# Expert down weights split in the mixer, and expert rows gated and written token by token

## The edit

1. In the mixer each of the 32 experts' down weights is loaded, split into high and low parts (ScalarE copies, VectorE subtracts, two experts per group), and both parts are stored to an array in HBM, with two sets of two buffers. The rows of x are loaded four groups ahead.
2. In attention the list of slots gets three numbers for each slot: the token, the row of the result that this pick of the token has, and its gate. The array that is cleared there is now one of 4 rows for each token.
3. In the expert stage the down weights come as two parts; the splitting there is gone. VectorE multiplies the item's result by the gate, and GpSimd writes it by indirect DMA to the rows of its tokens. The sync engine's loads stand in another order. The hidden tile lies in PSUM, and transposes and down products have one bank each instead of two.
4. In the combine stage a plain DMA brings the 4 rows of each token, GpSimd adds them and x, and the down product of a group is made after the up product of the next.

```diff
+                def load_rows(g):
+                    sp.wait_ge(x_in, DMA + 16 * g)
+                    apart(sp, k.past_sp)
+                    sp.dma_start(grouped(rows(k.x, g)),
+                                 dram["x"].rearrange("b t d -> t b d")[:, bass.ds(g * TG, TG), :]).then_inc(x_in, 16)
+
+                def load_down(g, a, i):
+                    sp.dma_start(down_raw[a][i][:],
+                                 experts[:, bass.ds(2 * g + i, 1), :, :].rearrange("p a c n -> p (a c) n"))\
+                      .then_inc(raw_in[a][i], 16)
+
+                def keep_down(g, a, i):
+                    sp.dma_start(parts[:, bass.ds(2 * g + i, 1), :],
+                                 down[a][i][:].bitcast(F32).rearrange("p h c n -> p (h c n)")[:, None, :])\
+                      .then_inc(kept[a][i], 16)
+
+                def period(g, a, n):
+                    for i in range(2):
+                        sp.wait_ge(low_rdy, ONE + 2 * g + i + 1)
+                        apart(sp, k.past_sp)
+                        if not isinstance(g, int) or g + 2 < NG:
+                            load_down(g + 2, a, i)
+                        keep_down(g, a, i)
+                    if not isinstance(g, int) or g + AHEAD < NG:
+                        load_rows(g + AHEAD)
+
+                load_rows(0)
                 for n in "kvro":
                     sp.dma_start(w[n][:], dram["w" + n].rearrange("(c p) n -> p c n", p=P)).then_inc(w_in, 16)
-
-                with sp.Fori(1, NG) as g:
-                    sp.wait_ge(x_in, DMA + 16 * g)
-                    sp.dma_start(grouped(rows(k.x, g)),
-                                 dram["x"].rearrange("b t d -> t b d")[:, bass.ds(g * TG, TG), :]).then_inc(x_in, 16)
-
+                for g in range(1, AHEAD):
+                    load_rows(g)
+                for g in range(2):
+                    for i in range(2):
+                        load_down(g, g, i)
+                period(0, 0, 0)
+                period(1, 1, 0)
+                with sp.Fori(1, (NG - AHEAD) // 2) as n:
+                    period(2 * n, 0, n)
+                    period(2 * n + 1, 1, n)
...
+                def down_high(g, a, n, i):
+                    act.wait_ge(raw_in[a][i], DMA + 16 * (n + 1))
+                    if at_least(g, 2):
+                        act.wait_ge(kept[a][i], DMA + 16 * n)
+                    act.activation(down[a][i][:, 0], down_raw[a][i][:], ACT.Copy).then_inc(high_rdy, 1)
+
+                def period(g, a, n):
                     keys(g, 0)
                     gate(g, 0)
                     if more(g):
                         norm_in(g + 1)
+                    down_high(g, a, n, 0)
                     keys(g, 1)
                     if at_least(g, 2):
                         norm_out(g - 2)
                     gate(g, 1)
+                    down_high(g, a, n, 1)
...
+                def down_low(g, a, i):
+                    dve.wait_ge(high_rdy, ONE + 2 * g + i + 1)
+                    dve.tensor_tensor(down[a][i][:, 1], down_raw[a][i][:], down[a][i][:, 0].bitcast(F32), ALU.subtract)\
+                       .then_inc(low_rdy, 1)
+
+                def period(g, a, n):
+                    if at_least(g, 1):
+                        down_low(g - 1, 1 - a, 1)
                     if at_least(g, 2):
                         residual(g - 2, 1)
                     if more(g):
...
                     if at_least(g, 1):
                         residual(g - 1, 0)
                     keyed(g, 1)
+                    down_low(g, a, 0)
                     summed(g, 1)
...
-                    sp.dma_start(k.out_d[bass.ds(g * FILLED, FILLED), :].rearrange("(p n) d -> p n d", p=P),
-                                 zero[:, None, :].to_broadcast([P, FILLED // P, D])).then_inc(filled, 16)
+                    sp.dma_start(k.part_d[bass.ds(g * GW * K, GW * K), :].rearrange("(p n) d -> p n d", p=P),
+                                 zero[:, None, :].to_broadcast([P, GW * K // P, D])).then_inc(filled, 16)
...
-                                k.tok[:, j:j + 1], None, bounds_check=SLOTS - 1, oob_is_err=False)\
+                                entry[:, j, q, :], None, bounds_check=SLOTS - 1, oob_is_err=False)\
                                 .then_inc(scattered, 16)
...
                 def load_down(w, a):
                     e = expert(w)
                     if at_least(w, 2):
-                        sp.wait_ge(dl_rdy, ONE + HC * (w - 1))
-                    sp.dma_start(raw_d[a][:], one(down_d, e)).then_inc(d_in[a], 16)
-
-                def store(w, a):
+                        sp.wait_ge(d_done, ONE + NP * (w - 1))
+                    sp.dma_start(wd_in[a][:].rearrange("p h c n -> p (h c n)")[:, None, :],
+                                 down_d[:, bass.ds(e, 1), :]).then_inc(d_in[a], 16)
+
+                def load_dest(w, a, i):
+
                     start = slots(w)
-                    sp.wait_ge(out_rdy, OUT + NP * (w + 1))
-                    sp.dma_start(k.out_d[bass.ds(start, SETW), :].rearrange("(p n) d -> p n d", n=TI), out[a][:])\
-                        .then_inc(stored[a], 16)
-
-                def item(w, a):
+                    if at_least(i, 1):
+                        sp.wait_ge(put[a], 16 * TI * i)
+                        apart(sp, k.past_sp)
+                    sp.dma_start(dest[a][:], k.slot_tok[bass.ds(start, SETW), :].rearrange("(p n) a -> p n a", n=TI))\
+                        .then_inc(dest_in[a], 16)
+
+                def item(w, a, i):
+
+                    load_gate(w + 2, a)
+                    load_dest(w - 1, 1 - a, i - 1 + a)
+                    load_up(w + 2, a)
                     load_tok(w + 2, a)
-                    load_up(w + 2, a)
-                    load_down(w + 1, 1 - a)
-                    if at_least(w, 1):
-                        store(w - 1, 1 - a)
+                    load_down(w, a)
...
+                def put_rows(w, a):
+                    pool.wait_ge(out_rdy, OUT + TI * (w + 1))
+                    apart(pool, k.past_pool)
+                    for n in range(TI):
+                        pool.indirect_dma_start(k.part_d, bass.IndirectOffsetOnAxis(ap=dest[a][:, n, 1:2], axis=0),
+                                                out[a][:, n, :], None).then_inc(put[a], 16)
+
+                def item(w, a, i):
+                    gather(w + 2, a, i + 1)
                     if at_least(w, 2):
-                        pool.wait_ge(d_done, ONE + NP * (w - 1))
-                    for m in range(HC):
-                        pool.wait_ge(dh_rdy, ONE + HC * w + m + 1)
-                        pool.tensor_tensor(wd[par][1][:, m, :], raw_d[par][:, m, :], wd[par][0][:, m, :].bitcast(F32),
-                                           ALU.subtract).then_inc(dl_rdy, 1)
+                        put_rows(w - 2, a)
...
-                def down_high(w, par, i):
-                    act.wait_ge(d_in[par], DMA + 16 * (i + 1))
-                    if at_least(w, 2):
-                        act.wait_ge(d_done, ONE + NP * (w - 1))
-                    for m in range(HC):
-                        act.activation(wd[par][0][:, m, :], raw_d[par][:, m, :], ACT.Copy).then_inc(dh_rdy, 1)
...
-                def copied(w, a, i):
-                    if at_least(i, 1):
-                        dve.wait_ge(stored[a], DMA + 16 * i)
-                    for h in range(NP):
-                        dve.wait_ge(d_done, ONE + NP * w + h + 1)
-                        dve.tensor_copy(out[a][:, 2 * h:2 * h + 2, :],
-                                        bank_d[a][0:RT, :].rearrange("p (t d) -> p t d", t=2)).then_inc(out_rdy, 1)
+                def gated(w, a, i):
+
+                    dve.wait_ge(dest_in[a], DMA + 16 * (i + 1))
+                    gate = dest[a][:].bitcast(F32)
+                    for n in range(TI):
+                        if n % 2 == 0:
+                            dve.wait_ge(d_done, ONE + NP * w + n // 2 + 1)
+                        dve.tensor_scalar(out[a][:, n, :], bank_d[0:RT, (n % 2) * D:(n % 2 + 1) * D],
+                                          gate[:, n, 2:3], None, ALU.mult).then_inc(out_rdy, 1)
...
+                def fetch_part(g, a):
+                    sp.dma_start(part[a][:].rearrange("p t q d -> p t (q d)"),
+                                 part_rows[:, bass.ds(g * TG, TG), :]).then_inc(part_in[a], 16)
...
+                def group(g, a, i):
+                    if at_least(g, 2):
+                        store(g - 2, a)
+                    if not isinstance(g, int) or g + 2 < NG:
+                        sp.wait_ge(acc_rdy, ONE + 4 * (g + 1))
+                        apart(sp, k.past_sp)
+                        fetch(g + 2, a)
+                        fetch_part(g + 2, a)
...
-                def fetch(g, i, a, first=False):
-                    if not first:
-                        pool.wait_ge(row_in[a], 16 * TG * K * i)
```

(133 more changed lines are left out.)

369 lines of the change are left out of this document (170 added, 199 removed).

## The computation

```python
x = layernorm(x + mixer(x))                   # k, v, r, running sum of k*v, out
x = layernorm(x + xattn(x, context))          # 8 heads of 64, context of 192 columns
# the third part, x: 8192 tokens
shared  = silu(x @ sg) * (x @ su) @ sd        # hidden size 512
gates, experts = softmax(top_4(scores within the best 4 of 8 groups))
pos  = running count of the tokens of each expert;  keep = pos < 1280
buf[expert, pos] = x[token]
out_e = silu(buf @ wg) * (buf @ wu) @ wd      # for each of the 32 experts
routed[token] = sum over the 4 picks of out_e[expert, pos] * gate * keep
x = layernorm(x + shared + routed)
```

## Where the time went without the edit

| what | before |
| --- | --- |
| median of 3 runs | 2512.62 us |
| the profiled execution | 2521.22 us |
| its span | 2519.4 us |
| TensorE matmul busy | 2080.1 us (83%) |
| VectorE busy | 1621.3 us (64%) |
| ScalarE busy | 1241.3 us (49%) |
| GpSimd busy | 1357.7 us (54%) |
| moved by DMA | 319.52 MB, mean 127 GB/s |

### One profiled run, no edit

The page is one execution under the profiler, slowest core; times in us unless marked ns, Lnnn a source line. Parts: engine busy times, 40 slices in busy tenths (PEclk is TensorE's granted clock), DMA queues, the critical chain, the costliest instruction groups (busy, mean ns, idle before and its releaser), DMA issues. The chain is left out here.

```text
span 2519.4 us, 52254 instructions
## 1 busy us (share of the span) xinstructions
PE 2080.1 (83%) x14104; PEld 1794.9 (71%) x14104; DVE 1621.3 (64%) x3992; ACT 1241.3 (49%) x3483; POOL 1357.7 (54%) x1664
## 2 busy tenths in 40 slices
PE   6999599999999997149999999999996576656764
PEld 3555477777777775149999999999996465545653
DVE  4666467777777776337777777777775255554455
ACT  3555365555555554037777777777774111111111
POOL 3666323666667665545555555555553544445553
PEclk9999799999999998569999999999998787777886
DMA  4100031332424231036666666666665323223332
GB/s 137 58 0 0 11 110 60 81 96 58 117 58 117 59 108 51 9 121 241 230 241 231 242 231 238 232 232 239 233 233 167 121 88 94 81 87 100 100 96 63
DMA packets 241877, 319.52 MB, mean 127 GB/s; under 512 B 38649, under 2 KB 162337, under 8 KB 241826
## 3 DMA queue, kind: packets, MB, share of 16 engines
q1 hardware_dynamic: 212322, 260.55, 31.2%
q0 software_dynamic: 29504, 58.37, 7.7%
HBM read 235.70 MB, written 83.14 MB: 127 GB/s over the span
## 5 line engine op out<-in xcount | busy, mean ns | idle before, releaser
L1436 POOL DMA_INDIRECT e_xg<-x_rows,e_tok x188 | 199.4, 1061 | 340.7 <-DMA e_tok<-slot_token 185.4
L1021 POOL DMA_INDIRECT slot_token<-tok,a_slot_i x256 | 271.0, 1059 | 168.0 <-issue 90.6
L1721 POOL DMA_INDIRECT f_row<-expert_rows,f_idx x256 | 250.8, 980 | 90.2 <-issue 77.9
L1614 DVE TENSOR_TENSOR e_hid<-e_sg,e_u 128x256 f32<-128x256 f32 x368 | 155.2, 422 | 135.1 <-PE e_u L1289 106.8
L1812 ACT ACTIVATE f_sg<-f_g 128x512 f32<-128x512 f32 x64 | 38.2, 596 | 391.4 <-remote 170.2
L1564 ACT ACTIVATE e_sg<-e_g 128x256 f32<-128x256 f32 x368 | 141.2, 384 | 179.6 <-PE e_g L1289 178.5
L1289 PE MATMUL f_d<-f_wdh,f_hth 128*128 128x256 f32 x256 | 89.8, 351 | 137.3 <-DVE f_htl L1841 136.3
L891 ACT ACTIVATE a_prob<-a_s,a_ntop 128x128 f32<-128x128 f32 x512 | 179.8, 385 | 1.7 <-DVE a_ntop L1227 0.5
L1882 DVE TENSOR_TENSOR f_hid<-f_sg,f_u 128x512 f32<-128x512 f32 x64 | 43.9, 686 | 201.8 <-issue 127.2
L1289 PEld LDWEIGHTS f_d<-f_wdh,f_hth 128*128 128x128 f32 x256 | 64.5, 252 | 141.7 <-DVE f_htl L1841 95.3
L1445 POOL TENSOR_TENSOR e_wd1l<-e_raw_d,e_wd1h 128x256 fp32r<-128x256 f32 x184 | 130.4, 742 | 35.9 <-ACT e_wd1h L1543 35.8
(11 more groups left out here) (287 smaller groups left out, 7801.8 us busy)
## 6 DMA issues: line engine op xcount, KB each, us to landing
e_raw_g<-in_eg SPq DMA_DIRECT2D x94, 512.0 KB
e_raw_u<-in_eu SPq DMA_DIRECT2D x94, 512.0 KB
e_raw_d<-in_ed SPq DMA_DIRECT2D x93, 512.0 KB, 4.9
expert_rows<-a_zero SPq DMA_DIRECT2D x16, 2560.0 KB
expert_rows<-e_out SPq DMA_DIRECT2D x92, 256.0 KB, 2.1
x<-in_x SPq DMA_DIRECT2D x16, 512.0 KB, 3.3
x_rows<-x SPq DMA_DIRECT2D x16, 512.0 KB
f_xs<-x_rows SPq DMA_DIRECT2D x16, 512.0 KB
```

Source lines behind the costliest of these rows:

```text
L1021: pool.indirect_dma_start(k.slot_tok, bass.IndirectOffsetOnAxis(ap=slot_i[:, j, q:q + 1], axis=0), k.tok[:, j:j + 1], None, bounds_check=S ...
L1436: pool.indirect_dma_start(xg[a][:, n, :], None, k.x2_d, bass.IndirectOffsetOnAxis(ap=tok[a][:, n:n + 1], axis=0))\
L1614: dve.tensor_tensor(hid[m % 2][:], sg[m % 2][:], bank_u[m % 2][:, 0:SETW], ALU.mult)\
L1721: pool.indirect_dma_start(row[a][:, j, q, :], None, k.out_d[0:SLOTS, :], bass.IndirectOffsetOnAxis(ap=idx[a][:, j, q:q + 1], axis=0))\
```

## Measured

The edit cost 3.8% of the run time.

| | before | after |
| --- | --- | --- |
| median of 10 runs each | 2518.57 us (2504.61 to 2520.60) | 2611.37 us (2603.16 to 2618.82) |
| ratio after/before, with its 95% interval | | 1.0377 (1.0357 to 1.0398) |
| the profiled execution | 2521.22 us | 2612.01 us |
| its span | 2519.4 us | 2610.2 us |

What follows compares the result with a forecast made beforehand. The prediction took TensorE to set the pace in the combine stage after the change and to stay the limit in the expert stage. 2512.6 - 215 (combine) + 10 (mixer) was rounded to 2305 us, range 2240 to 2365 us.

Steps and rivals of the forecast that it cites:

- The combine stage: Combine stage: TensorE sets the pace at 17.5 us per group at full clock; the stage takes 372 us, 215 us saved.
- 2 us per group for late reloads: Combine stage: allowance for reloads that each now stand behind a store, taking a group to 19.5 us.
- In the expert stage TensorE is busy 320 of 320 us and stays so: Expert stage: TensorE stays the limit; less splitting frees GpSimd and ScalarE, not the path, so no gain.
- The way to the other side: Expert stage and mixer: indirect writes and larger loads give 11.7 us per item, mixer 30 us longer, about 2567 us; slower 0.05.
- +10 us forecast: Mixer: VectorE gets 2 x 1.23 us more work per group of some 17 us; 10 us added for a longer chain.
- the sum: Whole kernel: 2512.6 - 215 (combine) + 10 (mixer), rounded to 2305 us.

## Afterwards

### Why the prediction was wrong

**The main cause.** The kernel became slower because the expert stage went from 8.95 to 12.27 us per item, +305 us, and most of that came through the order in which two queues issue, not through work or bytes. The load of an item's destinations waits until the rows of an earlier item have landed; the token list stands behind it on the sync engine; GpSimd's gathers wait for that list; and GpSimd's next writes stand behind the gathers. One turn is 12.20 us in the trace, an item's time, while TensorE is busy only 263 of 320 us. With GpSimd's writes put ahead of its gathers, and nothing else changed, the kernel took 2465.99 us, and the sync engine's wait for landed writes fell from 190.0 to 26.9 of 400 us. With the gathers also held back until the item's last up product it took 2358.98 us, 252 us below the 2611.37 us of the change as it was made (one run each, the second on a chip where the kernel before took 2538.70 us). In these runs the stretch from the expert stage's first transposes to the combine's is 142 and 251 us shorter, so the gain lies where the loss did. The other 53 us of the stage's loss are open.

**The combine stage: right.** The prediction said that TensorE would set the pace there, at 17.5 us per group of full clock, and that with 2 us per group for late reloads 215 us would be saved. TensorE was busy 100 of 100 us at a granted clock of 1.00, from the third on the groups are 17.54 us apart, and from its first transposes on the stage is 242 us shorter. The reloads took nothing, so the allowance was not needed.

**"In the expert stage TensorE is busy 320 of 320 us and stays so": the step that failed.** It read the bound from the kernel before and carried it over a change in which the order of every queue was made new. A busy share of 100% says that the feeding was quick enough in the old order. It says nothing of a new order in which loads wait for writes and writes wait for loads. What ruled in its place was the round trip of 12.20 us, with TensorE busy 263 of 320 us. The diff shows the circle to whoever follows it: the wait on the writes at the head of the destinations' load, the token list after it, the gathers after that and the writes after the gathers. Its length could have been estimated ahead. In the kernel before, the sync engine's issues come some 1.3 us apart (1404.53, 1405.91, 1407.18 us), an indirect DMA takes 0.98 us and 0.3 us to the next, and the landings from 1180 to 1900 us are (KB each, median us from issue to landing):

```profile
expert_rows<-e_out SPq DMA_DIRECT2D x81, 256.0 KB, 2.1
...
e_tok<-slot_token SPq DMA_DIRECT2D x81, 1.0 KB, 1.7
```

Two issues, a list's landing, four indirect DMAs and a landing of written rows, taken as that of the store, make 2.6 + 1.7 + 5.1 + 2.1 = 11.5 us, an estimate well over the 8.95 us of an item.

**The way to the other side: the size was near, the cause was not.** For a slower kernel the prediction named 11.7 us per item, through slow indirect writes and larger loads, a mixer 30 us longer, and about 2567 us. Measured were 12.27 us (over 8.95, not 9.1) and 43 us. But with half of the down weights' bytes left out and the order as it was, the time stayed at 2613.45 us, at a DMA share of 0.52. The larger loads were not it. The writes count, by their place in the queue and by the 1.8 us until they have landed; a slower kernel had a chance of only 5%.

**The mixer: +10 us forecast, +43 measured.** The term took only the work that VectorE gets, 133 to 149 of 200 us, and that engine still has room. The loss is in the order again: ScalarE's second copy stands ahead of what the next group needs, and moving it behind brought 8 to 12 us back. For the rest there is only an argument: one small operation of GpSimd takes 1.1 us in place of 0.20 in 6 of 32 cases, and ScalarE, in order, waits up to 2.06 us for its result.

**Attention: -14 us, not in the sum.** The stage became 14 us shorter, and the prediction had no term for it. Its cause was not looked for.

**What is left open.** Even with the round trip cut and the indirect DMAs in two pairs an item takes 9.48 us, not 8.95. Late signals have a part in it: ScalarE's silu began on average 0.04 us after the end of its product's record before, and 0.22 us in that run. Two gathers more per item in the kernel before, with nothing else changed, brought 0.34 us and 10.27 us per item. So the indirect DMAs bring it, and TensorE's signals are what comes late, to VectorE as well; how, isn't settled, nor whether it is the number in a row or GpSimd's load that counts. That the hidden tile lies in PSUM now, and that transposes and down products have one bank each, was put back in no run and may have a part too. Two single runs are not understood: with the writes ahead, half of the down weights' bytes left out was 39 us slower (2504.70 us), and down weights in pieces of 1 KB in place of 8 KB were 67 us faster (2398.53 us), on another chip than the run they are compared with, whose kernel before differed by 5 us.

### What to carry to other kernels

When a change gives an engine's queue a new order, follow each wait through every queue until it comes back to where it started: a circle's length, issue to landing at each step, divided by the items that one turn carries, is a lower bound on the time of an item, and no engine has to be busy for it. A stage in which all engines and the DMA became less busy at once may have such a circle; here the cure was an order (results out ahead of the next loads in), not less work. Moving an entry to the front of one queue may only make the circle span two items: with the token list put ahead of the destinations, a turn took 22.1 us for two in place of 12.20 us for one. The steps of a circle are not constants either: in that run 4.97 us passed from the end of the writes' issue to the load that waited for them, in place of 1.81.

### What the hardware showed that was not expected

- While GpSimd issues indirect DMAs, TensorE's signals can come late to ScalarE and VectorE, engines that have no part in them: with two per item the silu began 0.04 us after its product's record on average, with four 0.12 to 0.55 us over the runs, in single cases over 2 us. Of the late ones, 175 of 177 belong to products whose record ends within 0.3 us of such an issue. The kernel before lost 103 us by two more gathers per item that nobody read (one run).
- The sync engine took 1.1 to 1.3 us from one issue to the next in the expert stage (1403.04, 1404.18, 1405.47, 1406.66, 1407.92 us), though each instruction's record is 0.33 to 0.38 us long. Where a load stands in the queue counts, even when nothing ahead of it waits.
- A larger DMA rate came with less waiting, not more: 279 GB/s at a share of 0.83 in the fastest run, 213 GB/s at 0.61 in the change as it was made.
